# Delta-rule loop: state products of keys and queries in one matmul, expands started earlier, more pacing matmuls

**Profile.** The page is one execution under the profiler, slowest core; times in us unless marked ns, Lnnn a source line. Parts: engine busy times, 40 slices in busy tenths (PEclk is TensorE's granted clock), DMA queues, the critical chain, the costliest instruction groups (busy, mean ns, idle before and its releaser), DMA issues.

```text
span 3530.9 us, 31402 instructions
## 1 busy us (share of the span) xinstructions
PE 2768.0 (78%) x11053; PEld 1691.1 (48%) x11090; DVE 2328.5 (66%) x2269; ACT 1236.2 (35%) x1663; POOL 1048.3 (30%) x516
## 2 busy tenths in 40 slices
PE   5888806998687999998647767878896778689887
PEld 2333705887246799975212223323332323377665
DVE  3655275887665566666498998999899997622222
ACT  3334000000212256633435444543544332333333
POOL 0000803444103000041054644545454652021111
PEclk8888956677798999999889989989998999899998
DMA  5332911000414366652144544544344456000000
GB/s 177 104 98 81 85 16 42 0 0 16 162 60 162 125 234 249 219 177 70 49 119 113 138 110 141 140 116 131 113 138 113 134 152 220 18 1 13 12 8 17
DMA packets 230911, 359.46 MB, mean 102 GB/s; under 512 B 88432, under 2 KB 106864, under 8 KB 225168
## 3 DMA queue, kind: packets, MB, share of 16 engines
q1 hardware_dynamic: 224816, 328.67, 33.0%
q0 software_dynamic: 5120, 16.78, 1.4%
q10 hardware_dynamic: 864, 12.58, 0.9%
HBM read 304.26 MB, written 65.27 MB: 105 GB/s over the span
## 4 chain that ended last, share of the span: by engine, by line
PE 45%; DVE 29%; issue 14%; ACT 6%; DMA 3%; POOL 1%; SPq 1%; PEldq 0%; PEld 0%; DVEq 0%; POOLq 0%; ACTq 0%
DVE arena L1157 13%; DVE arena L1164 6%; PE psum L2062 5%; PE psum L1680 4%; PE psum L1681 3%; PE psum L2167 2%; PE psum L387 2%; PE psum L2156 2%; PE psum L1423 2%; PE psum L1425 2%; PE psum L1424 2%; PE psum L394 2%; PE psum L1668 1%; PE psum L1669 1%; PE psum L1518 1%
## 5 line engine op out<-in xcount | busy, mean ns | idle before, releaser
L607 POOL TENSOR_TENSOR arena<-arena 128x1024 f32<-128x1024 f32 x256 | 629.4, 2460 | 672.5 <-DVE arena L1164 382.3
L1573 PE MATMUL psum<-arena,cst 128*128 128x512 f32 x1024 | 549.3, 668 | 290.1 <-DVE arena L1164 256.7
L1157 DVE TENSOR_TENSOR_SCAN arena<-psum,arena 128x512 f32<-128x512 f32 x512 | 595.9, 1204 | 29.9 <-POOL arena L607 19.6
L800 ACT ACTIVATE psum<-arena,negA 128x512 f32<-128x512 f32 x512 | 351.3, 690 | 645.1 <-DVE arena L1157 644.8
L1573 PEld LDWEIGHTS psum<-arena,cst 128*128 128x128 f32 x1024 | 193.8, 205 | 632.1 <-DVE arena L1164 396.2
L1761 POOL TENSOR_TENSOR arena<-arena,cst 128x1024 f32<-128x1024 f32 x96 | 222.4, 2331 | 640.0 <-DMA v_tok<-arena 352.9
L1164 DVE TENSOR_TENSOR arena<-arena 128x1024 f32<-128x1024 f32 x256 | 371.6, 1452 | 0.0
L1518 PE MATMUL psum<-arena 128*128 128x512 f32 x512 | 238.9, 613 | 30.9 <-DVE arena L1127 19.3
L1680 PE MATMUL psum<-r 128*128 128x512 f32 x512 | 209.7, 410 | 33.5 <-ACT arena L888 23.7
L2062 PE MATMUL psum<-arena 128*128 128x512 f32 x384 | 190.4, 653 | 49.1 <-DVE arena L1908 24.7
L1271 DVE TENSOR_TENSOR r<-arena,r 128x512 fp32r<-128x512 f32 x64 | 44.2, 692 | 266.6 <-ACT r L893 266.6
(11 more groups left out here) (274 smaller groups left out, 5420.8 us busy)
## 6 DMA issues: line engine op xcount, KB each, us to landing
arena<-bc_scr SPq DMA_DIRECT2D x256, 512.0 KB, 4.9
arena<-w_exp SPq DMA_DIRECT2D x23, 1408.0 KB, 6.0
arena<-in_inw SPq DMA_DIRECT2D x32, 512.0 KB, 4.7
arena<-in_gu SPq DMA_DIRECT2D x24, 512.0 KB
x_scr<-arena SPq DMA_DIRECT2D x23, 512.0 KB, 6.5
arena<-in_dn SPq DMA_DIRECT2D x23, 512.0 KB, 6.9
arena<-x_scr SPq DMA_DIRECT2D x23, 512.0 KB, 7.3
o_scr<-arena SPq DMA_DIRECT2D x23, 512.0 KB, 5.9
```

What stands on the lines that cost most here:

```text
L607: nc.gpsimd.tensor_tensor(dB[:, k % 4], du[:, j:j + 2], BC[:, k % RING, 0].unsqueeze(1).broadcast_to([P, 2, T]), ALU.mult).then_inc(s["db_ ...
L800: nc.scalar.activation(psum[:, 2 + t], dt[:, b % 2, j + t], ACT.Exp, scale=negA2[:, at:at + 1]).then_inc(s["da_ok"], 1)
L1157: v.tensor_tensor_scan(dB[:, k % 4, t], psum[:, 2 + t], dB[:, k % 4, t], 0.0, ALU.mult, ALU.add).then_inc(s["sc"], 1)
L1573: ins = mm(psum[:, t], ident, dB[:, k % 4, t], start=(n == 0), stop=(n == NS - 1))
```

**Timings so far.**

| what | value |
|---|---|
| median of 3 runs | 3533.43 us (3532.69 to 3536.18) |
| the profiled execution | 3532.69 us, span 3530.9 us |
| TensorE matmul busy | 2768.0 us (78%) |
| VectorE busy | 2328.5 us (66%) |
| ScalarE busy | 1236.2 us (35%) |
| GpSimd busy | 1048.3 us (30%) |
| mean granted TensorE clock | 0.883 |
| the loop of 32 steps | 558 to 868 us of the span |

**Computes.**

```python
def step(S, inp):
    q_t, k_t, v_t, g_t, b_t = inp
    S = S * jnp.exp(g_t)[..., None, None]
    mem = jnp.einsum('bhk,bhkv->bhv', k_t, S)
    delta = (v_t - mem) * b_t[..., None]
    S = S + jnp.einsum('bhk,bhv->bhkv', k_t, delta)
    o_t = jnp.einsum('bhk,bhkv->bhv', q_t, S)
    return (S, o_t)
S0 = jnp.zeros((q.shape[0], H, DK, DV), q.dtype)
_, o = jax.lax.scan(step, S0, (qt, kt, vt, gt, bt))
```

**Change tried.** The products of the state with keys and with queries become one matmul of 256 columns for each tile, at the start of the step, into banks 0 to 3 (two for each parity of the step). ScalarE's copy takes both halves, 128x512 instead of 128x256, to a kst twice as large. The separate query product later in the step is gone; Vn times AX_ goes to bank 6, and VectorE adds it to the query half of kst instead of copying the sum out of PSUM. GpSimd's expands wait only for the key transposes of two steps before, no longer for R and for the output matmul. One pacing matmul ahead of TX times R becomes four, and four more stand between TX times R and the state's update. Waits on the output (o_ok) stand ahead of the first product, the copy and the transpose.

```diff
--- before.py
+++ after.py
@@ -172,7 +172,7 @@
         S = tA[:, 0:512].rearrange("p (s l v) -> p s l v", s=2, l=TL)
         R = tA[:, 512:1024].rearrange("p (s l v) -> p s l v", s=2, l=TL)
         Vn = tA[:, 1024:1536].rearrange("p (s l v) -> p s l v", s=2, l=TL)
-        kst = tA[:, 1536:1792].rearrange("p (g m) -> p g m", g=HG)
+        kst = tA[:, 1536:2048].rearrange("p (g w m) -> p g w m", g=HG, w=2)
         small = sb("small", [P, 64])
         cst = sb("cst", [P, a["cst"].shape[1]])
         c0 = [0]
@@ -249,7 +249,7 @@
                 ("wl_ok", "bc_mm", 4 * B), ("bx_mm", "g_mm", 8 * B), ("bxh_ok", "ab_mm", 2 * B), ("bxl_ok", "gt_a", 2 * B),
                 ("bg_mm", "gt_d", 2 * B), ("bu_mm", "qs_ok", NQKV * B), ("bs_ok", "kx_ok", NCH), ("ba_ok", "kx2_ok", NCH),
                 ("bt_mm", "qx_ok", NCH), ("bah_ok", "tx_ok", NCH), ("bal_ok", "ax_ok", NCH), ("bd_mm", "ks_mm", NCH),
-                ("bo_ok", "r_ok", 2 + NCH), ("cm_a", "tr_mm", NCH), ("cm_ok", "vn_ok", NCH), ("pad_ok", "st_mm", NCH), ("ct_mm", "kst_ok", NCH),
+                ("bo_ok", "r_ok", NCH), ("cm_a", "tr_mm", NCH), ("cm_ok", "vn_ok", NCH), ("pad_ok", "st_mm", NCH), ("ct_mm", "kst_ok", NCH),
                 ("cx_ok", "kst_mm", NCH),
                 ("w_in0", "m_in", 256), ("w_in1", "t_out", 128), ("xr_in0", "xload", 64),
                 ("xr_in1", "wload", 48), ("oo_out0", "g_out", 64), ("oo_out1", "vt_out", 64)):
@@ -1773,9 +1773,7 @@
                 for u in range(2):
                     c = 2 * half
                     pool.wait_ge(s["kt_mm"], c + u + 1)
-                    pool.wait_ge(s["r_ok"], c + u + 2)
                     expand(KX[:, u], KQ[:, 0], c + u, s["kx2_ok"])
-                    pool.wait_ge(s["o_mm"], c + u + 1)
                     expand(QX[:, u], QT, c + u, s["qx_ok"])
             for b in range(B):
                 u = b % 2
@@ -1853,7 +1851,8 @@
                 for u in range(2):
                     c = 2 * half
                     act.wait_ge(s["ks_mm"], c + u + 1)
-                    nc.scalar.copy(kst, psum[:, u, 0:HG * P].rearrange("p (g m) -> p g m", g=HG)).then_inc(s["kst_ok"], 1)
+                    act.wait_ge(s["o_ok"], c + u + 2)
+                    nc.scalar.copy(kst, psum[:, 2 * u:2 * u + 2, 0:2 * P].rearrange("p g (w m) -> p g w m", w=2)).then_inc(s["kst_ok"], 1)
                     act.wait_ge(s["tr_mm"], c + u + 1)
                     nc.scalar.copy(Vn[:, u], psum[:, 6, 256:512].rearrange("p (l v) -> p l v", l=TL)).then_inc(s["vn_ok"], 1)
 
@@ -1898,7 +1897,6 @@
             dve.sem_inc(s["ab_used"], 2)
             dve.sem_inc(s["g_ev"], 2)
             dve.sem_inc(s["kdx_ok"], 1)
-            dve.sem_inc(s["r_ok"], 2)
             for b in range(B):
                 for c in range(NQKV):
                     dve.wait_ge(s["first_ok"], NQKV * b + c + 1)
@@ -2013,8 +2011,8 @@
                                     ALU.add).then_inc(s["s_ok"], 1)
 
                     dve.wait_ge(s["o_mm"], 2 + i + 1)
-                    v.tensor_copy(O[:, :, :, ds(i * CH, CH)],
-                                  psum[:, 2:4, 0:P].rearrange("p g (h i) -> p g h i", h=8)).then_inc(s["o_ok"], 1)
+                    v.tensor_tensor(O[:, :, :, ds(i * CH, CH)], kst[:, :, 1].rearrange("p g (h i) -> p g h i", h=8),
+                                    psum[:, 6, 0:256].rearrange("p (g h i) -> p g h i", g=HG, h=8), ALU.add).then_inc(s["o_ok"], 1)
 
             def gated(b):
 
@@ -2131,10 +2129,13 @@
                     i = c + u
 
                     pe.wait_ge(s["kx2_ok"], i + 1)
+                    pe.wait_ge(s["qx_ok"], i + 1)
+                    pe.wait_ge(s["o_ok"], i + 1)
                     pe.wait_ge(s["s_ok"], i + 1)
                     for l in range(TL):
                         q = DV * (l % B)
-                        ins = mm(psum[q:q + DV, u, l // B * P:(l // B + 1) * P], S[:, u, l], KX[:, u, l], start=True, stop=True)
+                        ins = mm(psum[q:q + DV, 2 * u + l // B, 0:2 * P], S[:, u, l], KQX[:, u, l].rearrange("p w m -> p (w m)"),
+                                 start=True, stop=True)
                     ins.then_inc(s["ks_mm"], 1)
 
                     def keys_t(ls):
@@ -2145,22 +2146,18 @@
                     pe.wait_ge(s["kdx_ok"], i + 1)
                     keys_t(range(4))
                     pe.wait_ge(s["kst_ok"], i + 1)
+                    pe.wait_ge(s["o_ok"], i + 2)
                     for g in range(HG):
-                        ins = nc.tensor.transpose(psum[:, 6, g * P:(g + 1) * P], kst[:, g], ident)
+                        ins = nc.tensor.transpose(psum[:, 6, g * P:(g + 1) * P], kst[:, g, 0], ident)
                     ins.then_inc(s["kst_mm"], 1)
                     keys_t(range(4, TL)).then_inc(s["kt_mm"], 1)
-                    pace(u, 1)
-                    pe.wait_ge(s["r_ok"], 2 + i + 1)
+                    pace(2 * u, 4)
+                    pe.wait_ge(s["r_ok"], i + 1)
                     pe.wait_ge(s["tx_ok"], i + 1)
                     for l in range(TL):
                         ins = mm(psum[:, 6, 256 + l * DV:256 + (l + 1) * DV], TX[:, u, l], R[:, u, l], start=True, stop=True)
                     ins.then_inc(s["tr_mm"], 1)
-
-                    pe.wait_ge(s["qx_ok"], i + 1)
-                    pe.wait_ge(s["o_ok"], i + 2)
-                    for l in range(TL):
-                        q = DV * (l % B)
-                        mm(psum[q:q + DV, 2 + l // B, 0:P], S[:, u, l], QX[:, u, l], start=True, stop=False)
+                    pace(2 * u, 4)
                     pe.wait_ge(s["vn_ok"], i + 1)
                     pe.wait_ge(s["kdx_ok"], 1 + i + 1)
                     for l in range(TL):
@@ -2169,7 +2166,7 @@
                     pe.wait_ge(s["ax_ok"], i + 1)
                     for l in range(TL):
                         q = DV * (l % B)
-                        ins = mm(psum[q:q + DV, 2 + l // B, 0:P], Vn[:, u, l], AX_[:, u, l], start=False, stop=True)
+                        ins = mm(psum[q:q + DV, 6, l // B * P:(l // B + 1) * P], Vn[:, u, l], AX_[:, u, l], start=True, stop=True)
                     ins.then_inc(s["o_mm"], 1)
 
             def mean_squares(b):
```

**Outcome.** The kernel now needs 1.1% more time.

The changed kernel takes 3575.34 us (median of 4 runs, 3564.75 to 3577.44) where the kernel before takes 3534.80. The two medians are 40.5 us apart; the ratio on record is 1.0107, 95% interval 1.0088 to 1.0127, which makes the kernel slower by about 38 us. The profiled execution took 3556.71 us (span 3554.9 us), 19 us less than the median and less than each of the 24 others on record (3562.53 to 3583.00), so what its trace shows is less than the whole difference. VectorE clears the first state at 563.7 us and writes the last chunk's output at 913.5 us; before, these stood at 557.9 and 875.3. The loop of 32 steps thus went from 318 us (9.93 us a step) to 350 us (10.94 a step), 32 us more. The stretch ahead of the loop is 6 us longer and the rest behind it 14 us shorter in this pair of traces, in code that the change leaves alone.

What follows compares the result with a forecast made beforehand. The serial path of the delta-rule step was taken as the bound: 8.6 us plus 0.7, 0.3 and 0.9 gives about 10.5, 0.8 above 9.7, times 32 about 25 us. Forecast 3558 us, range 3514 to 3590.

Steps and rivals of the forecast that it cites:

- base: Delta-rule loop before the change: 32 steps in 310 us, 9.7 us each.
- Main cause: GpSimd's expand, starting when key transposes end, holds R by up to 1.7 us; 0.9 us net of the decay.
- Front of the step: First product of 256 columns and copy of 128x512 at the start of a step: 0.7 us added.
- The dropped query product: Separate query product removed from the step: gives back nothing at the full clock.
- pacing in its place: Four pacing matmuls where the query product stood: about 0.3 us beyond the copy.
- Pacing lifts the clock: Pacing matmuls in the loop raise TensorE's mean granted clock from 0.72 to about 0.9.
- The full-clock step: Loop step at the full clock: from 8.6 us to about 10.5 us, more where the clock falls.
- The opposite case: In the loop L2001 precedes GpSimd and pacing holds full clock: step about 9.1 us, kernel 3515 us; chance of faster 0.27.

**Why the prediction was right, with a base that was read short.**

**Main cause: GpSimd's expand, started one VectorE operation too early, holds that operation on the serial path.** The prediction said that the expand would begin when the key transposes end, just ahead of the second operation of R, and hold it by up to 1.7 us. In the changed kernel GpSimd starts at 710.93 us and the R operation at 711.04; it takes 2.09 us where it took 0.42, in 29 of the 32 steps, 48.3 us over the loop. With only a wait for R put back in GpSimd, the kernel took 3514.71 us, ratio 0.9924 to the kernel before, and its loop 303 us instead of 350. The whole loss, and more, hangs on that one wait.

The traces show which operations are concerned: those with two operands from SBUF (second R operation, decay, expands) stretch beside GpSimd, while the one that reads PSUM and the small table (128x1024) takes 1.21 us beside it, and as much in the last two steps, which have no GpSimd. The Trainium skill, "SBUF — State Buffer", section "SBUF: two separate sides", says that a VectorE operation with two SBUF inputs and a GpSimd operation that reads SBUF exclude each other for a whole instruction and that whichever starts first gets the pair of ports. The traces agree, on both sides of the order. In the changed kernel a start 0.11 us behind GpSimd's costs R 1.67 us. With the pacing of before put back in it, one R operation started 0.01 us behind GpSimd and took 2.19 us, and another started 0.06 us ahead and took 0.42, while GpSimd's pair of expands beside it took 5.01 us.

**Front of the step, right.** The prediction added 0.7 us for the product of 256 columns and the copy of 512. At the full clock the product takes 1.07 us where 0.65 stood, and the copy 0.58 instead of 0.37: 0.63 us together. At the lower level the product takes 1.93 us instead of 1.08. With the hold and the pacing both undone, so that the fused product is left and expands that run a step earlier, the kernel took 3546.31 us, ratio 1.0016 (0.9999 to 1.0032): nearly neutral in all.

**The dropped query product gives nothing back at the full clock, right; pacing in its place costs 0.3 us, right.** On the chain of the changed kernel the four matmuls stand with 0.86 us, where the query product had 0.57.

**Pacing lifts the clock, right.** Forecast 0.9, measured 0.92 (0.72 before). With the pacing of before the changed kernel took 3627.12 us, ratio 1.0226, at a clock of 0.67 in the loop. So the pacing is worth 1.19% beside the hold (1.0226 less 1.0107) and 0.92% without it (1.0016 less 0.9924), two values that their intervals don't separate; it hid part of the damage.

**The full-clock step, right; the base and the mean, wrong.** The prediction put a step at 10.5 us and the trace has 10.43. But it read the loop as 310 us for 32 steps, 9.7 each, where the window held 31 of the outputs; the loop took 318, 9.93 each. It then took a full-clock step less this mean of all steps, 0.8 us, for the whole difference. It said that a step would be longer where the clock falls, and gave that no term: seven steps took about 13.0 us, and the mean is 10.94. So the base was 0.23 us too short and the new step 0.44, and the two errors cancelled in part: 25 us were forecast, the loops of the profiled pair differ by 32, and the kernel is slower by about 38. The forecast of 3558 us lies 17 below the median of 3575.34, inside a range that ran from 3514 to 3590 and so had room for much else.

**The opposite case came true once its condition was made.** The prediction's strongest counter-case was that R gets in ahead of GpSimd and pacing keeps the clock, 9.1 us a step and 3515 us. With a wait for R put back in GpSimd the step is 9.34 us at the full clock, 9.47 on the mean, and the kernel 3514.71 us. That the two times agree to the microsecond is luck: the kernel before took 3540.88 us beside that run and not the 3533 from which the prediction counted, so that the gain is 26 us where 18 were reckoned. The step is longer than 9.1 us, since VectorE's expand (2.19 us) and the decay (2.14) are held there.

**Wrong, in an expectation set down after the result: that a lower mean clock would spare the loop most of the hold.** For the changed kernel with the pacing of before, it was expected that steps at the lower level would end their key transposes too late to hold R. Ten steps did escape in this way, with transposes below the full clock. But 20 of 32 were held, since a loop at a mean clock of 0.67 still ran the transposes of most steps at the full clock and fell to the lower level behind R: TX times R, or only the state's update KDX times Vn behind it, took about 3.6 us in such steps, where each took 1.9 to 2.0 in full-clock ones.

The Trainium skill, "TensorE: Matmul & The Clock Gate", section "Part 1: The HAM clock gate", ties the rate to how busy the array has been lately. The runs agree in that more pacing went with a higher clock each time, but the busy time that the profile shows doesn't order them: TensorE was busy for 294.61 of 318 us at a clock of 0.72 before, and for 294.77 of 350 us at 0.92 in the changed kernel.

What stays open: why the part behind the loop was 14 us shorter in the one profiled execution, and the part ahead of it 6 us longer. Ahead of the loop the three kernels in which GpSimd starts early took 562 to 564 us and the three others 557 to 560, and 4.5 of the 6 us are a longer wait of VectorE for a DMA (20.2 us instead of 15.7); no run shows whether that follows from the change. With these 6 us and the 32 of the loop the traces come to the 38 us of the ratio. Whether the new pacing without the fused product would do better still wasn't tried, nor the old wait of GpSimd in the changed kernel.

**What to carry to other kernels.**

Before a GpSimd operation is released earlier, look at what VectorE runs at that moment: an operation with two SBUF operands that lies on the serial path may lose almost a whole GpSimd operation (1.67 us here, of an expand of 1.92) to a lead of 0.1 us, and a wait that looks superfluous may be what keeps the order. Put the hold where there is slack, and then look again, since with R free it was VectorE's held expand and decay that set the step. Price such a hold with the clock in view: in both pairs of kernels that differ by the hold, the one with it had the lower clock (0.92 against 0.98 with strong pacing, 0.67 against 0.81 with weak), and the kernel lost 1.83% and 2.10%, which the intervals don't separate.

**What the runs showed of the hardware beyond what was expected.**

Eight bf16 pacing matmuls of 512 columns a step, instead of one, took the loop's granted clock from 0.67 to 0.92 in the same program with the hold, and from 0.81 to 0.98 without it. And a scheduling fault came back multiplied: in the kernel before, letting the keys' expand start early took the loop from 318 to 434 us, with VectorE busy for 255 us where it had been for 257. TensorE was busy for 371.57 us instead of 294.61 with the same matmuls, at a clock of 0.61 instead of 0.72; so 77 of the 116 us are matmuls that took longer, and the rest is TensorE waiting. And which engine waits for the other turned within less than 0.1 us: R was held when it started 0.01 us behind GpSimd, and wasn't when it started 0.06 us ahead.
